# Mamba stage of a fused block: GpSimd's order of work, the decays' PSUM banks, and who splits the first pass's gate weights

**Trace summary.** How to read it: one execution, slowest core, us unless ns; L and a number is a source line. 1 busy time by engine, 2 the same in 40 slices (tenths; PEclk the granted TensorE clock), 3 DMA queues, 4 the chain that set the end, 5 groups by cost and what they waited for, 6 DMA issues and landing times. The chain is left out here.

```text
span 1255.2 us, 29878 instructions
## 1 busy us (share of the span) xinstructions
PE 1076.7 (86%) x10396; PEld 927.6 (74%) x10396; DVE 926.6 (74%) x2285; ACT 677.5 (54%) x1586; POOL 633.7 (50%) x682
## 2 busy tenths in 40 slices
PE   4499999999999999559988889988889888885566
PEld 4488888888888888458787777867778787774354
DVE  6657776767777777588686878868788686785896
ACT  4455555565556656346365553745637355461475
POOL 3466666666667887546345362553645436361200
PEclk9689999999999999679999999989999898999598
DMA  7211111111111220100000000000000000001001
GB/s 180 66 56 52 59 50 58 59 42 40 35 42 48 75 64 1 68 0 2 1 0 0 0 0 0 0 0 0 0 0 0 0 0 0 1 1 55 5 30 34
DMA packets 32825, 35.24 MB, mean 28 GB/s; under 512 B 13777, under 2 KB 22417, under 8 KB 32529
## 3 DMA queue, kind: packets, MB, share of 16 engines
q1 hardware_dynamic: 32784, 34.73, 9.1%
HBM read 31.57 MB, written 3.15 MB: 28 GB/s over the span
## 5 line engine op out<-in xcount | busy, mean ns | idle before, releaser
L1327 DVE SCALAR_TENSOR_TENSOR xc<-m_pC,conv_w,xc 128x248 f32<-128x248 f32 (+2 forms) x576 | 224.2, 458 | 18.3 <-ACT xc L1136 18.2
L654 ACT ACTIVATE prob<-a_pS,nmax 128x257 f32<-128x257 f32 x256 | 119.5, 473 | 176.5 <-DVE nmax L701 157.3
L1452 PE MATMUL m_pC<-m_xrTs,w_high 128*128 128x256 f32 x768 | 156.1, 308 | 43.3 <-POOL m_xrTs L65 29.5
L1136 ACT ACTIVATE xc<-m_pC,conv_b,conv_w 128x256 f32<-128x256 f32 x192 | 98.0, 563 | 144.7 <-PE m_pC L1452 144.6
L1452 PEld LDWEIGHTS m_pC<-m_xrTs,w_high 128*128 128x128 f32 x768 | 120.9, 203 | 55.7 <-POOL m_xrTs L65 30.9
L1090 POOL TENSOR_TENSOR sz<-xc,sz 128x512 f32<-128x512 f32 x64 | 99.0, 1547 | 104.9 <-DVE xc L1348 104.9
L1098 POOL TENSOR_TENSOR m_r<-las,upto 128x1024 fp32r<-128x1024 f32 x32 | 60.6, 1914 | 136.0 <-PE m_pM L1477 85.1
L65 POOL TENSOR_TENSOR kT<-kT_in,kT 128x257 fp32r<-128x257 f32 x128 | 88.8, 694 | 70.5 <-ACT kT L642 70.2
L1044 POOL TENSOR_TENSOR wt<-gm,dec 128x512 f32<-128x512 f32 x64 | 86.5, 1356 | 69.1 <-DVE gm L1335 69.1
L65 POOL TENSOR_TENSOR ctxT<-ctxT_in,ctxT 128x512 fp32r<-128x512 f32 x64 | 75.9, 1187 | 87.7 <-DVE ctxT L60 87.7
L701 DVE TENSOR_REDUCE nmax<-a_pS 128x2 f32<-128x514 f32 x128 | 88.7, 693 | 38.7 <-PE a_pS L862 37.7
(11 more groups left out here) (217 smaller groups left out, 2457.7 us busy)
## 6 DMA issues: line engine op xcount, KB each, us to landing
ctx_rows<-in_ctx SPq DMA_DIRECT2D x64, 256.0 KB, 2.6
w_stage<-in_in_w SPq DMA_DIRECT2D x8, 388.0 KB, 3.2
x_all<-in_x SPq DMA_DIRECT2D x4, 512.0 KB, 5.8
w<-in_w SPq DMA_DIRECT2D x2, 1024.0 KB, 10.4
w_out<-in_out_w SPq DMA_DIRECT2D x4, 512.0 KB, 4.2
sz<-in_in_w SPq DMA_DIRECT2D x2, 1024.0 KB, 6.2
out<-f_y SPq DMA_DIRECT2D x16, 128.0 KB, 1.7
w1T_dram<-w1T SPq DMA_DIRECT2D x1, 512.0 KB, 2.6
```

Source lines behind the costliest of these rows:

```text
L654: act.activation(prob[:, i, g, 0:S], pS[:, half, 0:S], ACT.Exp, bias=nmax[:, i, c, half:half + 1], accum_out=rsum[:, i, g:g + 1]).then_inc ...
L1136: act.activation(conv_out(j), pC[s % 2][:, i * W2:(i + 1) * W2], ACT.Identity, bias=conv_b[:, j:j + 1], scale=conv_w[:, j, TAPS - 1:TAPS]) ...
L1327: ins = stt(out, new, conv_w[:, j, TAPS - 1 - k:TAPS - k], out, ALU.mult, ALU.add)
L1452: ins = pe.matmul(pC[s % 2][:, i * W2:(i + 1) * W2], w[:, c, col:col + P].bitcast(F32R), xrTs[:, xp, c, :].bitcast(F32R), start=(n == 0 an ...
```

**Starting point.**

| | before |
|---|---|
| median of 3 runs | 1256.31 us (1253.26 to 1256.99) |
| the profiled execution's own time | 1256.96 us |
| its span in the profile | 1255.2 us |
| TensorE busy (matmul) | 1076.7 us, 86% |
| VectorE busy | 926.6 us, 74% |
| ScalarE busy | 677.5 us, 54% |
| GpSimd busy | 633.7 us, 50% |
| granted TensorE clock, mean | 0.941 |

**Reference program.**

```python
def _mamba_layer(hidden_states, norm_w, in_proj_w, conv_w, conv_b, dt_bias, A_log, D, gate_norm_w, out_proj_w):
    x = _rmsnorm(hidden_states, norm_w)
    proj = jnp.einsum('bsd,de->bse', x, in_proj_w)
    z, xBC, dt_raw = ...                                  # 2048 | 3072 | 32 columns
    xBC = _silu(conv1d_causal(xBC, conv_w) + conv_b)      # 4 taps
    xs, Bg, Cg = ...                                      # 32 heads of 64; 8 groups of 64
    dt = jax.nn.softplus(dt_raw + dt_bias)
    dA = jnp.exp(dt * A)
    # scan: h = dA_t * h + (dt_t * x_t) B_t ;  y_t = h C_t
    y = y + D[None, None, :, None] * xs
    g = y * _silu(z)
    g = (gg * jax.lax.rsqrt(var + EPS)) * gate_norm_w     # var over each of 8 groups
    return residual + jnp.einsum('bsd,de->bse', g, out_proj_w)
```

**Change tried.** GpSimd computes the scan weights of group `g + 2` before it gates group `g`, and the low part of the next pass's tokens after the gating of group 4 instead of group 5. The decays of the first tile are written to the transposes' two banks (now one tensor `pX`) instead of `pM`. They wait for the first half of the previous pass's last accumulations, the second tile's decays for all of them, and the first transposes for the exponential of the first tile. The accumulation counter starts at 5 instead of 1. The low parts of the gate weights, needed once ahead of the first pass, are computed by VectorE instead of GpSimd, one half before and one half after the first operations on dt.

```diff
--- before.py
+++ after.py
@@ -1001,8 +1001,9 @@
         pC = [ctx.enter_context(nc.psum_tensor(f"m_pC{i}", [P, 512], F32)) for i in range(2)]
         pZ = ctx.enter_context(nc.psum_tensor("m_pZ", [P, 512], F32))
         pM = ctx.enter_context(nc.psum_tensor("m_pM", [P, 1024], F32))
-        pT = [ctx.enter_context(nc.psum_tensor(f"m_pT{i}", [P, 512], F32)) for i in range(2)]
-        pO = (pT[0][:, :], pT[1][:, :], pM[:, 0:512], pM[:, 512:1024])
+        pX = ctx.enter_context(nc.psum_tensor("m_pT", [P, 1024], F32))
+        pT = [pX[:, 0:512], pX[:, 512:1024]]
+        pO = (pT[0], pT[1], pM[:, 0:512], pM[:, 512:1024])
 
         one_ok = sem("one_ok")
         in_wz = [sem(f"in_wz{c}") for c in range(DC)]
@@ -1021,6 +1022,7 @@
             sem(n) for n in ("xrT_ps", "dt_ps", "m_ps", "conv_ps", "z_ps", "g_ps", "xt_ps", "y_ps", "ss_ps",
                              "ssT_ps", "o_ps"))
         FREE = 1
+        ACC = 5
         NCP = CC // 2
         AHEAD = 2 * CB // 2
         NS = MG // 2
@@ -1074,9 +1076,6 @@
                     pool.wait_ge(xrT_ok, 2 * DC * (u + 1))
                     low_part(pool, xrTs[:, 1], xrT[:], xrTs[:, 0]).then_inc(xlow_ok, 1)
                 tokens_low(0)
-                for c in range(DC):
-                    pool.wait_ge(wzh_ok, c + 1)
-                    low_part(pool, wz[:, 1, c, :], wz_in[:, c, :], wz[:, 0, c, :]).then_inc(wzl_ok, 1)
 
                 def group_weights(u, g):
                     if g >= 2:
@@ -1109,10 +1108,10 @@
                     group_weights(u, 0)
                     group_weights(u, 1)
                     for g in range(MG):
-                        gate(u, g)
                         if g + 2 < MG:
                             group_weights(u, g + 2)
-                        if g == 5 and more:
+                        gate(u, g)
+                        if g == 4 and more:
                             tokens_low(u + 1)
                 passes(body)(pool)
 
@@ -1161,13 +1160,13 @@
 
                 def dec_exp(u, q):
                     act.wait_ge(m_ps, 2 * u + q + 1)
-                    act.activation(dec[:, q, :], pM[:, :], ACT.Exp).then_inc(dec_e, 1)
+                    act.activation(dec[:, q, :], (pM if q else pX)[:, :], ACT.Exp).then_inc(dec_e, 1)
 
                 def x_t(u, g):
                     act.wait_ge(xt_ps, MG * u + g + 1)
                     if g >= 2:
                         act.wait_ge(y_ps, MG * u + g - 1)
-                    act.activation(xt[:, g % 2, :, :].rearrange("p q n -> p (q n)"), pT[g % 2][:, :], ACT.Copy
+                    act.activation(xt[:, g % 2, :, :].rearrange("p q n -> p (q n)"), pT[g % 2], ACT.Copy
                                    ).then_inc(xt_ok, 1)
 
                 def square(u, g):
@@ -1240,7 +1239,8 @@
             def _(dve):
                 own_ = Chain(dve, own, OWN)
                 ts, tt, stt = dve.tensor_scalar, dve.tensor_tensor, dve.scalar_tensor_tensor
-                for begun in (acc_ok, gv_ok, yadd_ok):
+                dve.sem_inc(acc_ok, ACC)
+                for begun in (gv_ok, yadd_ok):
                     dve.sem_inc(begun, FREE)
                 own_.begin(0)
                 for t in range(NT):
@@ -1365,14 +1365,14 @@
                     x = sh.x[:, ds(n, 1), :].rearrange("p a d -> p (a d)")
                     dve.wait_ge(o_ps, NS * n + i + 1)
                     for g in (2 * i, 2 * i + 1):
-                        dve.wait_ge(acc_ok, FREE + MG * n + g)
+                        dve.wait_ge(acc_ok, ACC + MG * n + g)
                         stt(x, pO[i][:, (g % 2) * D:(g % 2 + 1) * D], gr[:, q, g:g + 1], x,
                             ALU.mult, ALU.add).then_inc(acc_ok, 1)
 
                 def statistics(u, q):
 
                     n = 2 * u + q
-                    dve.wait_ge(acc_ok, FREE + MG * (n + 1))
+                    dve.wait_ge(acc_ok, ACC + MG * (n + 1))
                     dve.bn_stats(sh.stats[:, ds(n, 1), :].rearrange("p a n -> p (a n)"),
                                  sh.x[:, ds(n, 1), :].rearrange("p a d -> p (a d)")).then_inc(stats_ok, 1)
 
@@ -1423,8 +1423,13 @@
                     accumulate(u, 1, 3)
                     if more:
                         own_.end()
+                def gate_weights_low(c):
+                    dve.wait_ge(wzh_ok, c + 1)
+                    low_part(dve, wz[:, 1, c, :], wz_in[:, c, :], wz[:, 0, c, :]).then_inc(wzl_ok, 1)
                 norms(0)
+                gate_weights_low(0)
                 dt_raw(0)
+                gate_weights_low(1)
                 dt_series(0)
                 taps(0, 0)
                 taps(0, 1)
@@ -1468,13 +1473,10 @@
 
                 def decays(u, q):
                     pe.wait_ge(r_ok, 2 * (2 * u + q + 1))
-                    if q == 0:
-                        pe.wait_ge(acc_ok, FREE + 2 * MG * u)
-                    else:
-                        pe.wait_ge(dec_e, 2 * u + 1)
+                    pe.wait_ge(acc_ok, ACC + 2 * MG * u - (0 if q else MG // 2))
                     for i in range(2):
                         for part in range(2):
-                            ins = pe.matmul(pM[:, i * 512:(i + 1) * 512], sh.later_r[:, :].bitcast(F32R),
+                            ins = pe.matmul((pM if q else pX)[:, i * 512:(i + 1) * 512], sh.later_r[:, :].bitcast(F32R),
                                             r_[:, (2 * q + part) % 3, i * 512:(i + 1) * 512].bitcast(F32R),
                                             start=(part == 0), stop=(part == 1))
                     ins.then_inc(m_ps, 1)
@@ -1497,6 +1499,8 @@
 
                 def x_t(u, g):
                     pe.wait_ge(silu_ok, NCP * u + AHEAD + g + 1)
+                    if g == 0:
+                        pe.wait_ge(dec_e, 2 * u + 1)
                     if g >= 2:
                         pe.wait_ge(xt_ok, MG * u + g - 1)
                     for q in range(2):
@@ -1544,7 +1548,7 @@
                 def out(u, q, i):
                     pe.wait_ge(gate_ok, MG * u + 2 * i + 2)
                     if q == 1:
-                        pe.wait_ge(acc_ok, FREE + 2 * MG * u + 2 * i + 2)
+                        pe.wait_ge(acc_ok, ACC + 2 * MG * u + 2 * i + 2)
                     elif i < 2:
                         pe.wait_ge(xt_ok, MG * (u + 1))
                     else:
```

**Effect.** New time over old: 0.9543, so faster.

| | before | after |
|---|---|---|
| median | 1256.51 us | 1196.86 us (1196.35 to 1203.90, 4 runs) |
| ratio | | 0.9543, 95% interval 0.9509 to 0.9576 |
| the profiled execution's own time | 1256.96 us | 1203.90 us |
| its span | 1255.2 us | 1202.1 us |
| TensorE busy | 1076.7 us | 1064.7 us |

59.7 us are gone.

The account below looks back on a forecast made before the run. TensorE was taken to bound the stage, so its waits count. Terms 26 + 11 + 11 + 6 + 5 = 59 us, less 4 taken off, gave 1201 us, range 1190 to 1217.

Parts of the forecast that it names:

- the 4 us taken off: Deducted from the 59 us sum: the fifth gating comes some 1.3 us later, ScalarE's and VectorE's following taps with it.
- Tokens: TensorE's wait for the next tokens' low part: 4.2 us becomes about 0.5, 26 us over 7 passes.
- Clock behind that wait: TensorE's work behind the token wait, at granted clock 0.59: about 1.6 us shorter at full clock, 11 us in all.
- First tile's decays in the transposes' banks: First-tile decays no longer wait for the last accumulations: 11.1 us go.
- The wait for GpSimd's operand: The decays' second wait, 4.5 us: stays, as it hangs on the first decays.
- Scan weights ahead of the gating: Takes most of the scans' 7.2 us wait for their weights, over half in the last pass: 6 us.
- Gate weights on VectorE: Ahead of the first pass: VectorE gets about 2.3 us more work, 7.5 us of blocking go: 5 us gained.
- The strongest way to the other side: Later gatings and squares hold ScalarE's taps, VectorE arrives last before the sums, passes lose: 1262 us; slower given 0.01.

Follow-up runs that it names:

- the profile near the median: Second profile of the changed kernel, timed again with nothing altered: 1198.67 us beside 1255.33 for the kernel before, ratio 0.9547.

**Why the prediction was right.**

The main cause of the gain is the place of one GpSimd subtraction, the low part of the next pass's tokens. TensorE waited 4.2 us for it in each of seven passes, and its clock was low afterwards. Moving only that subtraction from behind the gating of group 5 to behind that of group 4 took the kernel from 1255.3 to 1225.6 us, 29.7 of the 56.7 to 59.7 us of the whole change: the wait fell by 17.1 us, and TensorE's busy time in the seven passes, the same matmuls at a higher clock, by 12.7. The forecast of 1201 us against 1196.9 measured came from waits read off TensorE's own list, and it held because TensorE's idle time in the seven passes fell by 35.5 us, about what the removed waits add up to, and hardly any came back behind another engine. That it is so close is in part luck: the tokens gave 3 us less than forecast and the clock 3 us more, and without the 4 us taken off as a reserve the sum would have been 1197.

- **Tokens, forecast 26 us.** The wait fell from 29.5 to 6.5 us, 23. It did not fall to the forecast 0.5 us a pass but to 0.93. The subtraction starts where it was forecast (38.8 us behind the first decays of its pass, forecast 38.7), but takes 1.72 us there, beside VectorE, and not 1.26, and TensorE itself comes 0.2 to 0.3 us earlier. Put ahead of the gating of group 4, it takes 1.27 us, the wait is gone, and the kernel takes 1190.7 us.
- **Clock behind that wait, forecast 11 us.** It gave about 14. Before, all seven passes had a part at half clock (a dip): three took 75.5 to 75.6 us, four 76.1 to 76.9. After, a pass without a dip is 68.85 us and one with a dip 70.4. TensorE's busy time in the seven passes, for the same matmuls, fell from 468.7 to 454.8 us, 13.9 less, in the profile near the median. The forecast took the first pass's 1.6 us for all seven; the other passes of the same trace showed more, up to 3.0 us (67.7 us busy against 64.7). It also expected the loss to end with the wait: in the first profile of the changed kernel three passes of seven still had it behind a wait of 0.93 us, and that execution took 1203.9 us.
- **First tile's decays in the transposes' banks, forecast 11 us.** The wait of 11.1 us went, and alone this gave 9.3 us. The clock took 1.4 us back: with the long token waits kept, the dips behind them became longer. The wait for GpSimd's operand, forecast to stay, grew from 5.1 to 5.7 us.
- **Scan weights ahead of the gating, forecast 6 us.** Alone it gave 11.0. The scans' waits fell by 5.4 us (7.2 to 1.8) and the token wait by 5.9, from 4.2 to 3.4 us a pass: GpSimd now makes weights in the time in which it used to wait for VectorE. The forecast counted the tokens' place in the order, not this idle time. Not all of these 11.3 us came through: a new wait of 0.2 us a pass for ScalarE's tokens, longer dips and one in the last pass left 7.7 us in the Mamba stage. The profiled executions are 12.0 us apart; the other 4.3 us lie in unchanged code ahead of the stage and behind it, for a reason that no run isolates. With the tokens moved too, the weights added only 5.2 us (1225.6 to 1220.4).
- **Gate weights on VectorE, forecast 5 us.** They gave 6.3 alone; the stretch up to the first decays fell from 30.9 to 25.2 us. Two VectorE operations of 64 columns had taken 3.69 and 4.12 us beside GpSimd's subtractions of 2048 columns and take 0.23 and 0.19 without. The cost of the move was sized well: a subtraction takes VectorE 2.29 us, though four times the 0.69 us from which the forecast took its 2.3 would be 2.8. The Trainium skill, GPSIMD Engine Reference, Specifications, says that GpSimd shares its SBUF interfaces with VectorE and contends with VectorE instructions in a two-port mode or with two SBUF inputs. This trace agrees as far as it goes: the first of the two operations reads `dtx` in SBUF twice, and the one just ahead of it, with one operand in PSUM, took 0.22 us beside the same subtraction. The second is a tensor-scalar with one SBUF input; in which mode it ran, no trace shows.
- **The 4 us taken off** for later gatings and squares were not needed. VectorE had idle time for them (59 of 69 us of a pass busy); that this took them up is likely, but no run isolates it.
- **The strongest way to the other side**, VectorE last before the sums, did not come: its wait for TensorE's norm sums was 1.69 us in the first pass before and 1.68 after.

GpSimd's order, the decays' banks and the gate weights, each alone, sum to 50.5 us, and the whole gave 56.7. In the seven passes they sum to 42.0 and the whole gave 49.4, and that difference is the clock. TensorE's idle time there fell by 35.8 us in the three and by 35.5 in the whole, its busy time by 6.2 and by 13.9. The rest does not add up either, and each number is of one execution: the last pass had a dip in every part and none in the whole's profile near the median, and the unchanged part behind the stage was 1.9 to 2.4 us shorter in every part than before, and in the whole 0.2. So a part's own number is uncertain by some 2 us more than the scatter of its runs says.

The Trainium skill, TensorE: Matmul & The Clock Gate, "What's actually happening", says that the low clock is the default and activity releases it. The traces agree that the dips come where TensorE idles, and that with no token wait none of the seven passes had one; but not that a shorter wait has fewer. With a wait of 1.8 us a pass one pass of seven dipped. With 0.93 us and one of 0.2 us shortly before it, one, three and four of seven did, in three profiles. What decides it there stays open.

**What to carry to other kernels.**

Before moving work between engines, look at what a helper engine does first among ready pieces. Here one changed line that put a 1.3 us subtraction earlier in GpSimd's order gave 29.7 us, because the bound engine was waiting for it in every pass. In such an order the piece whose reader is waiting goes first, and pieces whose inputs come early go in front of those whose inputs come late. Count the clock behind each wait over all passes, not in one. Expect the sum of parts timed alone to miss the whole by what the clock does, and compare the bound engine's idle time and busy time apart: here the idle time added up (35.8 and 35.5 us) and the busy time did not.

**What was not expected of the hardware.**

The granted clock fell to half behind a wait of 0.93 us in some passes and stayed full in others of the same execution (70.4 and 68.85 us), and stayed full in six of seven passes with a wait of 1.8 us. Of the two profiled executions of the changed kernel the one of 1203.9 us had three such passes and two such parts in the last pass, the one of 1199.3 us one such pass and none in the last.

GpSimd's subtraction of 512 columns took 1.26 us with VectorE quiet, 1.72 us where it started beside VectorE's multiply of two SBUF tensors and 1.92 to 1.93 us beside VectorE's gate-weight subtraction; VectorE's small operations were held for up to 4.12 us, nearly the length of one GpSimd subtraction of 2048 columns (9.04 us for two).
